# Global attention scores as three f32r products of high and low parts, and local attention scores in one four-way lump

**Profiler page.** One profiled execution on the slowest core, in us unless ns is written; L12 is line 12 of the kernel. 1 busy time (PEld: TensorE's weight loads), 2 busy tenths in 40 slices (PEclk: granted clock), 3 DMA queues, 4 the chain that ended last, 5 costly groups with the idle time before them and its releaser, 6 DMA issues.

```text
span 528.8 us, 9721 instructions; the slowest of 8 cores (522.4 to 528.8 us)
## 1 busy us (share of the span) xinstructions
PE 458.0 (87%) x3032; PEld 293.6 (56%) x3032; DVE 381.0 (72%) x1289; ACT 325.8 (62%) x841; POOL 155.8 (29%) x154
## 2 busy tenths in 40 slices
PE   1999999999999999999757877797979889786775
PEld 0344545444455455446535665685867677575664
DVE  3366666666656666776398799999999989886642
ACT  2586767776667667764143576687776767773621
POOL 0000040000000000000145657666667665655220
PEclk9999999999999999999966699899898979796977
DMA  7121212121011101110000011001010111000000
GB/s 205 34 51 31 67 46 58 49 53 31 25 41 41 42 2 39 41 42 22 20 20 21 20 43 25 15 5 30 3 34 14 25 24 25 14 24 3 14 6 20
DMA packets 19999, 17.49 MB, mean 33 GB/s; under 512 B 9026, under 2 KB 14316, under 8 KB 19948
## 3 DMA queue, kind: packets, MB, share of 16 engines
q1 hardware_dynamic: 19948, 16.86, 12.8%
HBM read 12.07 MB, written 0.59 MB: 24 GB/s over the span
## 4 chain that ended last, share of the span: by engine, by line
PE 24%; DVE 16%; ACT 5%; issue 3%; DMA 1%; SPq 1%; DVEq 0%
PE w_s_ps L929 4%; DVE w_t L1207 3%; PE w_o_ps L959 3%; PE w_x_ps L972 2%; ACT w_prob L1101 2%; PE w_m_ps L1001 1%; PE w_q_ps L882 1%; DMA w_XH<-H 1%; PE w_m_ps L1003 1%; PE w_k_ps L913 1%; PE w_pt_ps L939 1%; ACT w_V L1096 1%; DVE w_ss L1214 1%; DVE w_rn_t L577 1%; PE w_k_ps L882 1%
## 5 line engine op out<-in xcount | busy, mean ns | idle before, releaser
L410 ACT ACTIVATE prob<-biased,negmax 128x512 f32<-128x512 f32 x128 | 91.2, 714 | 46.5 <-DVE negmax L479 46.3
L479 DVE CUSTOM_DVE_ANT_0 biased<-sc_ps,dist 128x512 f32<-128x512 f32 x128 | 81.1, 687 | 37.2 <-PE sc_ps L239 37.2
L250 PEld LDWEIGHTS pt_ps<-ident,prob 128*128 128x128 f32 x512 | 57.0, 141 | 43.3 <-issue 22.3
L489 DVE COPY PT<-pt_ps 128x512 f32<-128x512 f32 x64 | 44.2, 691 | 49.8 <-PE pt_ps L250 49.8
L250 PE MATMUL pt_ps<-ident,prob 128*128 128x128 f32 x512 | 68.7, 277 | 1.3 <-ACT PT L418 1.3
L239 PE MATMUL sc_ps<-kT,qT 64*128 64x512 f32 x256 | 64.7, 617 | 0.0
L267 PE MATMUL o_ps<-PT,V 128*64 128x512 f32 x256 | 62.2, 605 | 0.0
L786 POOL MEMSET w_kT<- 128x512 f32 x1 | 0.5, 524 | 185.6 <-POOLq L171 185.6
L418 ACT ACTIVATE PT<-pt_ps 128x512 f32<-128x512 f32 x64 | 38.0, 594 | 22.2 <-PE pt_ps L250 22.1
L1101 ACT ACTIVATE w_prob<-w_biased,w_negmax 128x128 f32<-128x128 f32 x128 | 49.6, 395 | 2.8 <-DVE w_negmax L1179 2.7
L818 POOL TENSOR_TENSOR w_prob<-w_prob,w_rinv 128x512 f32<-128x512 f32 x32 | 33.3, 1041 | 59.5 <-DVE w_rinv L1196 59.5
(11 more groups left out here) (156 smaller groups left out, 940.0 us busy)
## 6 DMA issues: line engine op xcount, KB each, us to landing
Rs<-r_rows SPq DMA_DIRECT2D x32, 128.0 KB, 3.0
w_V_even<-w_V SPq DMA_DIRECT2D x28, 128.0 KB, 2.3
thirds<-in_L_ffn_wqkv_dram SPq DMA_DIRECT2D x6, 256.0 KB, 3.3
r_rows<-rinvT SPq DMA_DIRECT2D x64, 1.0 KB
l_rope<-in_c_rope_dram SPq DMA_DIRECT2D x2, 512.0 KB, 4.6
l_w<-in_L_ffn_w_dram SPq DMA_DIRECT2D x2, 341.0 KB
X<-in_x_dram SPq DMA_DIRECT2D x2, 256.0 KB, 3.7
wqkv<-in_L_attn_Wq_dram SPq DMA_DIRECT2D x1, 512.0 KB, 6.2
```

Of the source, the lines that this page charges most:

```text
L250: ins = nc.tensor.transpose(pt_ps[:, h, q * P:(q + 1) * P], prob[:, g % 2, NT * h + q, k * P:(k + 1) * P], ident[:])
L410: nc.scalar.activation(prob[:, g % 2, i, :], biased[:, n % BIASED, :], ACT.Exp, bias=negmax[:, n:n + 1], scale=-1.0, accum_out=sums[:, g, ...
L479: nc.vector.tensor_tensor_reduce(out=biased[:, n % BIASED, :], in0=sc_ps[:, n % SC_BANKS, :], in1=dist[:, c:c + S], scale=slope(head), sca ...
L489: nc.vector.tensor_copy(PT[:, 1, n % PTN, :], pt_ps[:, 1, :]).then_inc(pt_copied[1], 1)
```

**Old kernel.**

- time, median of 3: 530.05 us (529.23 to 530.15)
- the profiled execution: time, span of its slowest core: 530.57 us, 528.8 us
- spans of the eight cores: 522.4 to 528.8 us
- busy, whole span: TensorE 458.0, VectorE 381.0, ScalarE 325.8, GpSimd 155.8 us
- 140 to 240 us (global attention): TensorE 99.75, VectorE 66.44, ScalarE 68.08 us, granted clock 1.00
- 360 to 420 us (stack): TensorE 50.80, VectorE 58.41, ScalarE 43.46 us, granted clock 0.94

**Computes.**

```python
x = x + global_attention(layernorm(x))     # 16 heads of 64, 512 tokens, distance bias
x = x + stack(layernorm(x))                # 2 layers, 8 heads of 64, windows of 64 tokens

def global_attention(x):
    xn = layer_norm(x, gamma, beta)
    q, k, v = heads(xn @ Wq), heads(xn @ Wk), heads(xn @ Wv)
    att = einsum('bhid,bhjd->bhij', q, k) / 8 + slope[h] * -abs(i - j)
    return merge(softmax(att) @ v) @ Wo

def layer(x):                              # of the stack
    q, k, v = split(shift_token(x) @ wqkv)
    q, k = rotary_xpos(l2norm(q) * qs, l2norm(k) * ksc)
    x = x + local_attention(q, k, v) @ wo  # each window of 64 sees itself and the one before
    h = layernorm(shift_token(x))
    a, g = split(h @ w1 + b1)
    return x + (a * gelu(g)) @ w2 + b2
```

**Modification.** In the global attention `qT` and `kT` become high parts (`qh`, `kh`, f32r, copied out by ScalarE) and low parts (`ql`, `kl`, what VectorE finds left after the high part is subtracted from the bank). Each score is the sum of qh·kh, qh·kl and ql·kh, with the two heads alternating. What waited for the copies waits for the low parts. The ring of biased scores goes from four tiles to three, and the first key copy moves from VectorE to ScalarE. In the stack the sixteen score products of a unit are issued in one lump, alternating over row and column halves, and its biases wait for the whole of it.

```diff
-    SC_BANKS, BIASED, PTN, OTN = 4, 4, 3, 11
+    SC_BANKS, BIASED, PTN, OTN = 4, 3, 3, 11
...
-    qT = sb("qT", [P, 2, S])
-    kT = sb("kT", [P, 2, S])
+    qh = sb("qh", [P, 2, S], F32R)
+    ql = sb("ql", [P, 2, S], F32R)
+    kh = sb("kh", [P, 2, S], F32R)
+    kl = sb("kl", [P, 2, S], F32R)
...
                 if q == 0:
-                    pe.wait_ge(q_copied, g + 1)
-                    pe.wait_ge(k_copied, g + 1)
-                for h in range(2):
-                    n = 8 * g + 2 * q + h
-                    if n >= SC_BANKS:
-
-                        pe.wait_ge(biased_done, n - SC_BANKS + 1)
-                    nc.tensor.matmul(sc_ps[:, n % SC_BANKS, :], qT[ROWS[h], g % 2, q * P:(q + 1) * P],
-                                     kT[ROWS[h], g % 2, :], start=True, stop=True).then_inc(score_done[h], 1)
+                    pe.wait_ge(q_low, g + 1)
+                    pe.wait_ge(k_low, g + 1)
+                for i, (a, b) in enumerate(((qh, kh), (qh, kl), (ql, kh))):
+                    for h in range(2):
+                        n = 8 * g + 2 * q + h
+                        if i == 0 and n >= SC_BANKS:
+
+                            pe.wait_ge(biased_done, n - SC_BANKS + 1)
+                        ins = nc.tensor.matmul(sc_ps[:, n % SC_BANKS, :], a[ROWS[h], g % 2, q * P:(q + 1) * P],
+                                               b[ROWS[h], g % 2, :], start=(i == 0), stop=(i == 2))
+                        if i == 2:
+                            ins.then_inc(score_done[h], 1)
...
-                pe.wait_ge(q_copied, g + 3)
+                pe.wait_ge(q_low, g + 3)
                 project_values(value_slot(g), m_ps[:])
...
-                pe.wait_ge(k_copied, g + 3)
+                pe.wait_ge(k_low, g + 3)
                 pe.wait_ge(out_scaled, NPAIR)
...
-                nc.scalar.activation(qT[:, g % 2, :], bank, ACT.Copy, scale=dist[:, DW + p:DW + p + 1])\
-                    .then_inc(q_copied, 1)
+                nc.scalar.activation(qh[:, g % 2, :], bank, ACT.Copy, scale=dist[:, DW + p:DW + p + 1])\
+                    .then_inc(q_high, 1)
...
+            copy_keys(0, pt_ps[:, 1, :])
             copy_queries(1, m_ps[:])
...
+            def lower_queries(g, bank):
+                if g >= G:
+                    return
+                p = g % NPAIR
+                dve.wait_ge(q_high, g + 1)
+                nc.vector.scalar_tensor_tensor(ql[:, g % 2, :], bank, dist[:, DW + p:DW + p + 1],
+                                               qh[:, g % 2, :].bitcast(F32), ALU.mult, ALU.subtract)\
+                    .then_inc(q_low, 1)
+
+            def lower_keys(g, bank):
+                if g >= G:
+                    return
+                dve.wait_ge(k_high, g + 1)
+                nc.vector.tensor_tensor(kl[:, g % 2, :], bank, kh[:, g % 2, :].bitcast(F32), ALU.subtract)\
+                    .then_inc(k_low, 1)
+
...
-            dve.wait_ge(k_done, 1)
-            nc.vector.tensor_copy(kT[:, 0, :], pt_ps[:, 1, :]).then_inc(k_copied, 1)
             dve.wait_ge(loaded.dist, 16)
+            lower_queries(0, pt_ps[:, 0, :])
+            lower_keys(0, pt_ps[:, 1, :])
+            lower_queries(1, m_ps[:])
...
                 stack_step(first)
+                lower_queries(g + 2, m_ps[:])
                 stack_step(first + 1)
                 take_odd(g, 1)
...
                 stack_step(first + 3)
+                lower_keys(g + 2, m_ps[:])
                 take_odd(g, 3)
...
-            def scores(n, h):
+            def scores(n):
                 l, j, s = unit(n)
-                r = HI if h else LO
...
-                    pe.wait_ge(biased_done, 2 * FPAIR * (n - 1) + FPAIR * (h + 1))
+                    pe.wait_ge(biased_done, 2 * FPAIR * n)
+
                 for p in range(FPAIR):
                     for o in range(2):
-                        ins = nc.tensor.matmul(s_ps[o * W:(o + 1) * W, h, p * P:(p + 1) * P],
-                                               qT[r, n % 2, p, o * W:(o + 1) * W],
-                                               window_keys(s, p, r, 2 * j + o), start=True, stop=True)
-                ins.then_inc(score_done, 1)
+                        for h, r in enumerate((LO, HI)):
+                            ins = nc.tensor.matmul(s_ps[o * W:(o + 1) * W, h, p * P:(p + 1) * P],
+                                                   qT[r, n % 2, p, o * W:(o + 1) * W],
+                                                   window_keys(s, p, r, 2 * j + o), start=True, stop=True)
+                ins.then_inc(score_done, 2)
...
                 if 0 <= k < U:
-                    scores(k, 0)
+                    scores(k)
                 if 0 <= k + 2 < U:
                     project(k + 2, 0)
...
                     turn_probs(k - 1, 0)
-                if 0 <= k < U:
-                    scores(k, 1)
                 if 0 <= k + 2 < U:
                     project(k + 2, 1)
...
-                dve.wait_ge(score_done, 2 * n + h + 1)
+                dve.wait_ge(score_done, 2 * (n + 1))
```

More of the change, by code:

```diff
@@ L142, in global_attention @@
     k_done = sem("k_done")
-    q_copied = sem("q_copied")
-    k_copied = sem("k_copied")
+    q_high = sem("q_high")
+    k_high = sem("k_high")
+    q_low = sem("q_low")
+    k_low = sem("k_low")
     score_done = [sem("score_done_a"), sem("score_done_b")]
@@ L329, in _ @@
                 if q == 0:
-                    pe.wait_ge(q_copied, 2)
+                    pe.wait_ge(q_low, 2)
                     project_keys(1, m_ps[:])
@@ L383, in copy_queries, with copy_keys @@
                 act.wait_ge(q_done, g + 1)
-                nc.scalar.activation(qT[:, g % 2, :], bank, ACT.Copy, scale=dist[:, DW + p:DW + p + 1])\
-                    .then_inc(q_copied, 1)
-            def copy_keys(g):
+                nc.scalar.activation(qh[:, g % 2, :], bank, ACT.Copy, scale=dist[:, DW + p:DW + p + 1])\
+                    .then_inc(q_high, 1)
+            def copy_keys(g, bank):
                 if g >= G:
@@ L390, in copy_keys @@
                 act.wait_ge(k_done, g + 1)
-                nc.scalar.activation(kT[:, g % 2, :], m_ps[:], ACT.Copy).then_inc(k_copied, 1)
+                nc.scalar.activation(kh[:, g % 2, :], bank, ACT.Copy).then_inc(k_high, 1)
             def copy_values(n, bank):
@@ L428, in _ @@
             exponential(0, 0, 0)
-            copy_keys(1)
+            copy_keys(1, m_ps[:])
             exponential(0, 0, 1)
@@ L455, in _ @@
                 exponential(g + 1, 3, 1)
-                copy_keys(g + 2)
+                copy_keys(g + 2, m_ps[:])
                 take_even(g, 3)
@@ L530, in _ @@
                     bias(0, q, h)
+                if q == 0:
+                    lower_keys(1, m_ps[:])
             dve.wait_ge(rinv_zeroed, 1)
```

**Effect.** Run time went up by 0.76%.

The changed kernel takes 534.55 us (532.46 to 534.9) against 530.12 us before: a ratio of 1.0076, 95% interval 1.0052 to 1.0099. The profiled execution took 532.46 us; its cores span 526.9 to 530.7 us. In some executions of the kernel before and of the two kernels that hold half of the change cores of one die ran at a lower granted clock and took longer; the times and ratios given here leave these out.

A forecast was written before the change was run, and what follows sets the result against it. TensorE was taken to set the pace in the global half, with VectorE nearly full in the stack. Plus 7 to 9 us globally, less 2 to 4 us in the stack, on 530.12 us gave 535 us, range 525 to 544.

The forecast's parts named there:

- the global half: Global attention: cheaper score products against new waits for VectorE and a longer start, put at plus 7 to 9 us.
- The first twelve units: Global half: twelve units pay for both waits, queries and keys, about 0.6 us each.
- The last four: Global half: the last four units about break even.
- a start longer by 1.3 us: Global half: the longer start adds 1.3 us.
- the row tiles run side by side: Global scores: f32r products in parallel row tiles save 0.4 to 0.5 us per half unit, some 14 us over 32 halves.
- the bank of the projections comes free one VectorE operation later: Global half: TensorE arrives 0.4 us earlier, is released 0.4 us later; each half grows about 0.3 us, keys likewise.
- The lump was forecast to free 0.9 us of TensorE per unit: Stack's local scores: sixteen products take about the time of eight, freeing 0.9 us per unit; 2 to 4 us credited.
- The way to the other side: Stack keeps about 12 us of the lump, global half loses only 6: 524 us; faster by over 0.2% had 0.24.

**Why the prediction was right.**

The main cause, in one statement: the kernel became 4.4 us slower (530.12 to 534.55 us) because TensorE now waits, twice in a unit, until VectorE has made the low parts of queries and keys, and these waits cost more than the cheaper score products and the stack's lump give back. From kernel to kernel: the lump alone brings the time from 529.94 to 526.45 us; with the f32r products and VectorE's added work, but without the waits, it is 516.7 us; the waits raise it to 534.55 us, by 17.9 us. With the waits and f32 products the kernel took 544.82 us, so the products save 10.3 us there. The forecast was 535 us by this mechanism, with the global half at plus 7 to 9 us; with the stack as it was before the kernel took 537.27 us, plus 7.3.

That the sum came out within 0.5 us is in part luck, for its terms were off in both directions. The first twelve units were forecast to grow by 7.2 us; on core 6 they grew by 9.4, from 185.4 us (19.23 to 204.60) to 194.8 us (17.55 to 212.34). The last four were to break even and became 0.5 us shorter up to the first output product, and a start longer by 1.3 us is not seen. The lines in which the twelfth unit ends, before and after:

```profile
204.60 1.99 PE L239 MATMUL sc_ps<-kT,qT 64*128 64x512 f32 x8
...
212.34 0.50 PE L244 MATMUL sc_ps<-kh,qh 64*128 64x512 f32 x2
```

**The products are cheaper.** It was forecast that the row tiles run side by side and save 0.4 to 0.5 us per half unit (four scores), some 14 us. They run side by side: pairs of products, one step every 0.23 us. The saving is 0.33 us (1.92 us from scores to mix before, 1.59 or 1.60 after), since the first step takes 0.34 us and the way out to the next f32 product about 0.33. From the first scores to the first output product it is 10.1 us, both without the waits (228.3 to 218.2 us) and with them (247.3 to 237.2 us). The saving was sized too high. The Trainium skill, TensorEngine Tiling (Array Packing), section Tiling Modes, says that different tiles can load weights and multiply in parallel; the trace agrees, in pairs here and in fours in the stack, where sixteen 64x64 products take 1.04 us and eight took 1.02 us. It agrees before the change too: four f32 score products took 1.92 us, while one f32 product over all 128 rows took 1.05 us (162.77 to 163.82). So the gain comes from three f32r steps in place of an f32 product, and not from the row tiles.

**The waits cost more than they save.** It was forecast that the bank of the projections comes free one VectorE operation later, that TensorE gets there 0.4 us earlier and is released 0.4 us later, twice in a unit, and that the unit grows by about 0.6 us. The waits were sized right. Before the value projection TensorE loses 0.78 us (1.72 us after the transposes started, 0.94 us without the wait); after the keys it loses 0.70 us before the output products (1.58 against 0.88 us) and 0.66 us in units without them (1.63 against 0.97 us). The units grew by 0.86 us (15.98 to 16.84) with output products and by 0.78 us (14.12 to 14.90) without, because the products pay back only 0.33 us per half. That it is the wait, and not VectorE's added work, was shown by keeping the work and dropping the wait: 516.7 us, a unit of 15.33 us. With the wait and f32 products it was 544.82 us and 17.50 us. The wait is as long whichever products stand before it: 1.51 us per unit with f32r (16.84 less 15.33), 1.52 with f32 (17.50 less 15.98).

The bank is not all of it. In units 0 to 7 what waits after the keys is the next scores, which need the low part itself and use another bank. The forecast had the price of this wait right and spoke of the bank alone.

From the first scores to the first output product the waits cost 19.0 us (218.2 to 237.2, and 228.3 to 247.3 us), in the whole time 17.9 us. The rest lies in the start and the stack, which take up to 5 us more on one core than on another in the same execution; it was not followed further.

**The start was overestimated.** A start longer by 1.3 us was forecast. From the first key projection to the first scores the eight cores take 3.31 to 4.75 us before (mean 4.11) and 3.57 to 4.62 us after (mean 4.00): no growth is seen. On core 6 the first two low parts are made from 14.03 to 16.20 us, while TensorE projects the next queries, and it reaches the first scores at 17.55.

**The last units break even,** as forecast: unit 12 went from 13.09 to 13.25 us.

**The stack's gain is small.** The lump was forecast to free 0.9 us of TensorE per unit, of which 2 to 4 us in all were credited, as VectorE is nearly full there. The lump alone took 526.45 us against 529.94. From 300 to 480 us it frees 11.4 us of TensorE's busy time (147.8 to 136.4 us in the mean of the cores), while VectorE's stays (170.6 and 170.1 us). The size was right, but the gain is not a share of every unit. It arises where the stack begins: from the first unit's scores to the second's it is 13.3 us in the mean of the cores before and 11.1 us with the lump alone; from the sixth unit's to the last one's it is 139.6 and 139.9 us. With the changed global half it is the same: 13.4 and 11.1 us, then 140.4 and 139.7 us. On core 2 the stack starts at 261.0 us before and 261.1 us with the lump alone. Its busy times (us and records of TensorE, its weight loads, VectorE, ScalarE, GpSimd; then clock, DMA share, GB/s) are, before:

```profile
280.00:300.00 20.00, 15.42 (x89) 11.15 (x86) 16.21 (x65) 8.44 (x27) 11.48 (x10) 0.64 0.06 13
310.00:330.00 20.00, 15.80 (x169) 13.48 (x169) 19.87 (x72) 13.08 (x42) 14.18 (x15) 0.91 0.14 31
```

and with the lump alone:

```profile
280.00:300.00 20.00, 13.67 (x115) 9.80 (x117) 19.57 (x73) 11.60 (x39) 12.61 (x11) 0.74 0.11 25
310.00:330.00 20.00, 15.38 (x155) 13.25 (x158) 19.77 (x67) 11.04 (x36) 13.33 (x13) 0.74 0.12 27
```

VectorE had room at first (16.21 of 20 us) and none later (19.87). What went are its waits for the second scores and the transposed probabilities. These are the waits from 262 to 320 us on core 2 before (who waited for whom, us in total, times, longest); with the lump alone neither line is there:

```profile
DVE w_PT L1171 <- PE w_pt_ps L939: 2.9, 2, 2.1
DVE w_biased L1179 <- PE w_s_ps L929: 2.2, 3, 1.3
```

That VectorE holds back the rest is read from its busy share; no run relieved VectorE in the stack, so this stays an argument. The way to the other side, 12 us kept from the lump, did not happen.

**What to carry to other kernels.**

Cheaper products of high and low parts are paid for where the low part is made: ask which bank stays occupied while it is, what is waiting for that bank, and which products need the low part next. Here 0.69 to 0.75 us of VectorE work per copy, off the bottleneck by its busy share (69 of 100 us), cost the bottleneck engine about 1.5 us in each of the first twelve units: one bank passes queries, values and keys on, and the scores follow close behind their keys. Split a change that has two halves, and a half that has a gain and a price, before judging it: the lump alone (526.45 us) is faster than the kernel before, and with the f32r products but without the waits, in a kernel that leaves the low parts out from unit 2 on, 516.7 us were measured. When a gain is smaller than the work it frees, look where in time it arises: here it lay in the first units of the stack.

**What was not expected.**

The waits and the products' gain add up within 0.1 us: 0.69 and 0.54 us idle before the value projection and the output products whether the scores are f32 or f32r, and 10.1 us saved by the products with the waits or without. Sixteen 64x64 f32 products in four tiles took 1.04 us where eight in two tiles took 1.02 us, so twice the products took 0.02 us more. And TensorE idle for 7% of a stretch, in pieces of 0.5 to 0.8 us, kept its granted clock at 1.00.
